# Two expert mixtures of an eight-layer network: rows fetched to slots through an inverse table, weights staged elsewhere

## The diff under test

Routing now also builds, for each slot, the number of the token that it holds. Comparisons mark each choice's lane (slot modulo 128) and tile (slot divided by 128) as one-hot rows in bfloat16, and a chain of small products sums them into a table; unused slots read row 0 and write to spare rows. The rows are written to DRAM in the order of tokens during routing, and the expert stage gathers slots from them, one indirect transfer a tile (20 and 23) into the tile in SBUF. A group of four tiles is turned when it has landed, between experts. In layer 3 ScalarE copies each tile's second weights to a fixed place; some register loads move from TensorE to ScalarE and VectorE; the products of the second bias move into the routing stage; the first weights load during the mixer's scans, into room that the mixer used before them, and the second in the normalisation.

```diff
 # route_slots (layer 2; gate_slots has the same with TT for NA and TJ for SJ)
+            sp.wait_ge(row_ready, 2)
+            for k in range(2):
...
+                sp.dma_start(rows[k * TOK:(k + 1) * TOK, :].rearrange("(t p) w -> p t w", p=P), XR[k][:, :, :]).then_inc(rows_set, 16)
...
+            pe.wait_ge(named_set, 2)
+            for n in range(NA):
+                pe.wait_ge(lanes_set, n // 8 + 1)
+                mm = pe.matmul(found[:, :, :].rearrange("p a j -> p (a j)"), atlane[:, n, :],
+                               named[:, n, :, :].rearrange("p a j -> p (a j)"), start=(n == 0), stop=(n == NA - 1))
+            mm.then_inc(found_ready, 1)
...
+            step.then_wait(dve, dve.tensor_tensor(attile[:, :, :], spread(tilef[:, :], grid),
+                                                  countj[:, :].unsqueeze(1).broadcast_to(grid), ALU.is_equal))
+            dve.tensor_tensor(named[:, :, 0, :], attile[:, :, :], spread(choice[:, :], grid), ALU.mult).then_inc(named_set, 1)
+            dve.tensor_scalar(named[:, :, 1, :], attile[:, :, :], token[:, :], None, ALU.mult).then_inc(named_set, 1)
+            part = [P, 8, P]
+            for q in range(NA // 8):
+                n = slice(8 * q, 8 * q + 8)
+                dve.tensor_tensor(atlane[:, n, :], spread(lanef[:, n], part), lane128[:, :].unsqueeze(1).broadcast_to(part),
+                                  ALU.is_equal).then_inc(lanes_set, 1)
+            dve.wait_ge(found_ready, 1)
...
 # expert_slots
-            for t in range(TT):
-                for k in range(2):
-                    pool.indirect_dma_start(slots, bass.IndirectOffsetOnAxis(ap=idx[:, k, t:t + 1], axis=0),
-                                            XR[k][:, t, :], None).then_inc(put, 16)
             for j in range(SJ):
+                pool.indirect_dma_start(XS[:, j, :], None, rows,
+                                        bass.IndirectOffsetOnAxis(ap=source[:, j:j + 1], axis=0)).then_inc(rows_in[j // 4], 16)
...
+            turn_rows(0)
             for e in range(NE):
                 up(e)
+                if e + 1 < NE and group_of(e + 1) > group_of(e):
+                    turn_rows(group_of(e + 1))
                 if e:
                     down(e - 1)
 # gate_slots
-            for e in range(NE):
-                sp.dma_start(W1[:, e * 512:(e + 1) * 512], d["f3_w1"][e * P:(e + 1) * P, :]).then_inc(w1_in, 16)
-            for e in range(NE):
-                sp.dma_start(W2[:, e * 512:(e + 1) * 512], d["f3_w2"][e * P:(e + 1) * P, :]).then_inc(w2_in, 16)
+            for j in range(TJ // 2):
+                acts.append(act.value_load(eid[0:1, j:j + 1], min_val=0, max_val=NE - 1))
...
 # expert_tiles
-            which = [pe.value_load(eid[0:1, j:j + 1], min_val=0, max_val=NE - 1) for j in range(TJ)]
...
-                    mm = pe.matmul(outp[j % 2][:, :], a[:, j % 2, c, :], W2[:, bass.ds(which[j] * 512 + c * P, P)],
+                    mm = pe.matmul(outp[j % 2][:, :], a[:, j % 2, c, :], w2s[:, j % 3, c * P:(c + 1) * P],
...
+            def fetch(j):
+                if j >= 3:
+                    act.wait_ge(out_ready, j - 2)
+                act.activation(w2s[:, j % 3, :], W2[:, bass.ds(which[j] * 512, 512)], ACT.Copy).then_inc(w2_set, 1)
...
                 if j + 2 < TJ:
+                    if j + 2 >= 10:
+                        name(j + 2)
                     fetch(j + 2)
 # l3_mixer, SyncE
             for q in range(3, ROWS):
                 b_row(q)
+                if q % 3 == 1 and q // 3 <= len(later[0]):
+                    dst, src = later[0][q // 3 - 1]
+                    sp.dma_start(dst, src).then_inc(later[1], 16)
```

More of the change, by code:

```diff
@@ L1834 @@
 SJ = SLOTS // P
-ROW = P + 2
+WROW = P + 1
+NA = 2 * TT
 YROWS = 2 * TOK + SLOTS
@@ L1858, in l2_moe, with route_slots @@
                                     (same, d["same16"]), (pickrow, d["pickrow"])], (wr, lg))
-            route_slots(nc, d, ident, lg, prio, digits, same, pickrow, XR, XS, idx, W, slots, Y, w_in, slots_set, y_set)
-        expert_slots(nc, x, ident, XR, XS, idx, W, slots, Y, w_in, slots_set, y_set)
-def route_slots(nc, d, ident, lg, prio, digits, same, pickrow, XR, XS, idx, W, slots, Y, w_in, slots_set, y_set):
+            route_slots(nc, d, ident, lg, prio, digits, same, pickrow, XR, XS, source, home, W, rows, Y, w_in, rows_set, y_set)
+        expert_slots(nc, x, ident, XR, XS, source, home, W, rows, Y, w_in, rows_set, y_set)
+def route_slots(nc, d, ident, lg, prio, digits, same, pickrow, XR, XS, source, home, W, rows, Y, w_in, rows_set, y_set):
     R = P // NE
@@ L1877, in route_slots @@
         cnt, flag = sb("cnt", [P, 1]), sb("flag", [P, 1])
-        tokid, dump, base = sb("tokid", [P, TT]), sb("dump", [P, 2, TT]), sb("base", [P, NE])
+        token, choice, base = sb("token", [P, 1]), sb("choice", [P, NA]), sb("base", [P, NE])
+        count128, countj = sb("count128", [P, P]), sb("countj", [P, SJ])
+        lane128 = sb("lane128", [P, P], BF16)
+        spot, lane, tile = (sb(n, [P, NA], I32) for n in ("spot", "lane", "tile"))
+        lanef, tilef = sb("lanef", [P, NA], BF16), sb("tilef", [P, NA])
+        atlane, attile = sb("atlane", [P, NA, P], BF16), sb("attile", [P, NA, SJ])
+        named = sb("named", [P, NA, 2, SJ], BF16)
+        spare, blank, number = sb("spare", [P, SJ]), sb("blank", [P, SJ]), sb("number", [P, SJ])
         kept2, prod2 = sb("kept2", [P, 2, TT, NE]), sb("prod2", [P, 2, TT, NE])
@@ L1904, in _ @@
                 sp.dma_start(y, zeros[:, :]).then_inc(y_set, 16)
[L1905 to L1908, removed]
+            sp.wait_ge(row_ready, 2)
+            for k in range(2):
+                if k:
+                    sp.wait_ge(copied, 1)
+                sp.dma_start(rows[k * TOK:(k + 1) * TOK, :].rearrange("(t p) w -> p t w", p=P), XR[k][:, :, :]).then_inc(rows_set, 16)
+            sp.wait_ge(rows_set, 32)
             sp.wait_ge(y_set, 32)
@@ new lines, in _ @@
+            step.mark(dve.tensor_scalar(lane[:, :], spot[:, :], P - 1, None, ALU.bitwise_and))
+            step.then_wait(dve, dve.tensor_scalar(tile[:, :], spot[:, :], 7, None, ALU.arith_shift_right))
+            step.mark(dve.tensor_copy(lanef[:, :], lane[:, :]))
+            step.then_wait(dve, dve.tensor_copy(tilef[:, :], tile[:, :]))
+            grid = [P, NA, SJ]
+            step.then_wait(dve, dve.tensor_tensor(attile[:, :, :], spread(tilef[:, :], grid),
+                                                  countj[:, :].unsqueeze(1).broadcast_to(grid), ALU.is_equal))
@@ L2048, in expert_slots @@
+            step.then_wait(dve, dve.scalar_tensor_tensor(home[:, :], number[:, :], -1.0, blank[:, :], ALU.add, ALU.add))
+def expert_slots(nc, x, ident, XR, XS, source, home, W, rows, Y, w_in, rows_set, y_set):
     FC = 4
+    OUTS = 3
     with ExitStack() as ctx:
@@ L2054, in expert_slots @@
         eo = sb("eo", [P, SJ, P])
-        home = sb("home", [P, SJ], I32)
         back = sb("back", [P, 2, TT, P])
         hid = [pb(f"hid{n}", [P, 512]) for n in range(4)]
-        outp = [pb(f"outp{n}", [P, 4, P]) for n in range(4)]
-        put, turned, turn_kept, home_set = sem("put"), sem("turned"), sem("turn_kept"), sem("home_set")
+        outp = [pb(f"outp{n}", [P, P]) for n in range(OUTS)]
+        turn = pb("turn", [P, 4, P])
+        turned, turn_kept = sem("turned"), sem("turn_kept")
         hid_ready, gate_done, act_ready = sem("hid_ready"), sem("gate_done"), sem("act_ready")
@@ L2087, in _ @@
         def _(sp):
[L2088 to L2091, removed]
             sp.wait_ge(sent, 16 * SJ)
@@ L2141, in _, with keep_turned @@
         def _(act):
-            for g in range(SJ // 4):
+            def keep_turned(g):
                 act.wait_ge(turned, g + 1)
[L2144 to L2149, removed]
+                act.activation(XT[:, g * 512:(g + 1) * 512], turn[:, :, :].rearrange("p a b -> p (a b)"), ACT.Copy).then_inc(turn_kept, 1)
+            keep_turned(0)
+            for e in range(NE):
+                for n in range(e * FC, (e + 1) * FC):
+                    act.wait_ge(hid_ready, n + 1)
+                    wait(act, act_ready, n - 1)
+                    act.activation(gate[:, n % 2, :], hid[n % 2 * 2][:, 0:CAP], ACT.Silu).then_inc(gate_done, 1)
+                if e + 1 < NE and group_of(e + 1) > group_of(e):
+                    keep_turned(group_of(e + 1))
         @block.vector
         def _(dve):
-            for g in range(SJ // 4):
-                dve.wait_ge(rows_in[g], 16)
-            dve.tensor_copy(home[:, :], XS[:, :, P + 1]).then_inc(home_set, 1)
             def mult(e):
@@ L2202, in l3_moe @@
         b1t = sb("b1t", [P, F3, TJ])
-        W1, W2 = sb("W1", [P, NE * 512]), sb("W2", [P, NE * 512])
+        W2 = sb("W2", [P, NE * 512])
         b2 = sb("b2", [NE, P])
-        slots = nc.dram_tensor("me3_slots", (TJ * P, ROW), F32, kind="Internal").ap()
+        rows = nc.dram_tensor("me3_rows", (TOK, P), F32, kind="Internal").ap()
```

(156 more changed lines are left out.)

159 lines of the change are left out of this document (81 added, 78 removed).

## What the kernel has to compute

```python
# layer 2 feed-forward: every expert keeps the 320 tokens of highest weight among those that chose it
# (two choices a token); a token's result is the weighted sum over the experts that kept it
hidden = silu(xn[tokens_of_e] @ wg[e]) * (xn[tokens_of_e] @ wu[e])     # 128 -> 512
y[tokens_of_e] += weight * (hidden @ wd[e])                            # 512 -> 128

# layer 3 feed-forward: one expert a token, all tokens kept
y[t] = relu(xn[t] @ w1[e] + b1[e]) @ w2[e] + b2[e]                     # 128 -> 512 -> 128
```

## The kernel as it stood

| what | before |
|---|---|
| time, median of 3 | 1985.84 us |
| the profiled execution | 1981.71 us, its span 1979.9 us |
| TensorE (PE) busy | 1519.4 us, 77% of the span |
| VectorE (DVE) busy | 1292.6 us, 65% |
| ScalarE (ACT) busy | 753.3 us, 38% |
| GpSimd (POOL) busy | 866.3 us, 44% |
| one VectorE reduce over 128x1024 float32 | 1220 ns |
| granted TensorE clock, mean of the span | 0.87 |

### Profiler output for the unedited kernel

One profiled execution on the slowest core, in us unless ns is written; L12 is line 12 of the kernel. 1 busy time (PEld: TensorE's weight loads), 2 busy tenths in 40 slices (PEclk: granted clock), 3 DMA queues, 4 the chain that ended last, 5 costly groups with the idle time before them and its releaser, 6 DMA issues. The chain is left out here.

```text
span 1979.9 us, 25385 instructions
## 1 busy us (share of the span) xinstructions
PE 1519.4 (77%) x8217; PEld 892.6 (45%) x8217; DVE 1292.6 (65%) x2913; ACT 753.3 (38%) x1153; POOL 866.3 (44%) x568
## 2 busy tenths in 40 slices
PE   3999999999899999999846779753229447677547
PEld 2554555555655555555623556533217212222447
DVE  5477777777667767777386544676503789989514
ACT  1444454454344545444335222321012364445112
POOL 0456655665446656565510100001143138898234
PEclk9899999999999999999779767875569768978758
DMA  1000000000000000000000000004120222211242
GB/s 53 6 1 6 5 5 5 5 5 6 1 6 6 5 5 5 0 5 0 1 13 0 7 6 10 20 0 181 26 62 21 59 68 81 84 66 53 33 139 74
DMA packets 47646, 56.36 MB, mean 28 GB/s; under 512 B 8769, under 2 KB 35034, under 8 KB 47314
## 3 DMA queue, kind: packets, MB, share of 16 engines
q1 hardware_dynamic: 44658, 49.40, 8.2%
q0 software_dynamic: 2912, 6.02, 0.9%
HBM read 42.85 MB, written 12.15 MB: 28 GB/s over the span
## 5 line engine op out<-in xcount | busy, mean ns | idle before, releaser
L486 ACT ACTIVATE l0a_E<-l0a_ring 128x1024 f32<-128x1024 f32 x192 | 150.4, 810 | 186.0 <-DVE l0a_scrap L892 178.9
L384 POOL TENSOR_TENSOR l0a_acc<-l0a_acc,l0a_E 128x1536 f32<-128x1536 f32 (+2 forms) x96 | 201.0, 2094 | 9.1
L2651 PE MATMUL mx_ysum<-mx_hst,main_ident 128*128 128x512 f32 x256 | 143.6, 697 | 41.2 <-POOL mx_hst L2770 34.2
L2785 POOL TENSOR_TENSOR mx_dBu<-mx_XI,mx_BB 128x1024 f32<-128x1024 f32 x64 | 139.5, 2207 | 47.8 <-DVE mx_DT L2825 47.8
L643 PE MATMUL l0a_agg<-l0a_E,l0a_VH 128*64 128x512 f32 (+3 forms) x768 | 150.8, 499 | 0.1
L643 PE MATMUL l0a_agg<-l0a_E,l0a_F 128*64 128x512 f32 (+3 forms) x768 | 149.1, 505 | 0.0
L887 DVE TENSOR_TENSOR l0a_ring<-l0a_ring,l0a_cap 128x256 f32<-128x256 f32 x128 | 55.0, 430 | 108.8 <-PE l0a_ring L633 108.8
L2754 ACT ACTIVATE mx_dA<-mx_DT,mx_A 128x512 f32<-128x512 f32 x128 | 87.7, 690 | 93.7 <-DVE mx_hst L2874 93.6
L925 DVE RECIPROCAL l0a_AT<-l0a_RB 128x128 f32<-128x128 f32 x128 | 111.9, 920 | 1.5
L2651 PEld LDWEIGHTS mx_ysum<-mx_hst,main_ident 128*128 128x128 f32 x256 | 54.8, 222 | 114.8 <-issue 56.1
L384 POOL TENSOR_TENSOR l0a_acc<-l0a_E 128x1792 f32<-128x1792 f32 x16 | 64.4, 4027 | 81.0 <-ACT l0a_E L486 81.0
(11 more groups left out here) (487 smaller groups left out, 3730.6 us busy)
## 6 DMA issues: line engine op xcount, KB each, us to landing
mx_BB<-mx_brows SPq DMA_DIRECT2D x32, 512.0 KB, 3.6
me_W<-in_f_w SPq DMA_DIRECT2D x16, 256.0 KB, 9.5
l0a_wp<-in_wqkv SPq DMA_DIRECT2D x16, 192.0 KB, 2.3
moe_Wg<-in_f_wg SPq DMA_DIRECT2D x8, 256.0 KB
moe_Wu<-in_f_wu SPq DMA_DIRECT2D x8, 256.0 KB
moe_Wd<-in_f_wd SPq DMA_DIRECT2D x8, 256.0 KB
moe_Y<-rt_zeros SPq DMA_DIRECT2D x2, 1024.0 KB, 10.8
e_back<-moe_Y SPq DMA_DIRECT2D x8, 256.0 KB, 4.6
```

What stands on the lines that cost most here:

```text
L384: pool.tensor_tensor(dst, src, E[:, :, ecol[jt]:ecol[jt] + w], ALU.add).then_inc(acc_done, 1)
L486: act.activation(E[:, :, at:at + n], pair(k % 2)[:, :, 0:n], ACT.Exp).then_inc(exp_done, 1)
L2651: mm = pe.matmul(ysum[h][:, c * 512:(c + 1) * 512], ident[:, :], hst[:, k % DEEP, c * 512:(c + 1) * 512], start=(n == 0), stop=(n == NS - ...
L2785: pool.tensor_tensor(dBu[:, k % DEEP, :], du_of(h, b), BB[:, q % 3, :], ALU.mult).then_inc(dBu_ready, 1)
```

## Expected

The prediction took GpSimd's queue of indirect transfers, with nothing beside it, to bound both expert stages. Savings of 27 us in layer 2 and 18 us in layer 3 sum to 45 us: 1941 us, 1927 to 1964 eight times in ten.

## Measured

The kernel now needs 2.5% less time.

The changed kernel took 1937.03 us, the median of 4 runs (1936.46 to 1941.01), against 1987.35 us (1979.84 to 1990.47, 4 runs) for the kernel before: a ratio of 0.9754, 95% interval 0.9731 to 0.9776, or 49 us less by that ratio (50.3 us between the medians). The profiled execution took 1941.01 us.

What follows compares the result with a forecast made beforehand.

Steps and rivals of the forecast that it cites:

- Layer 2, forecast 27 us: Layer 2's mixture: first expert product some 32 us earlier, about 5 us given back between experts, 27 us saved.
- The table was put at about 9 us: Layer 2's routing: four lane comparisons at no more than 1220 ns each, and smaller steps, about 9 us in all.
- Four gathers with their landing: Layer 2, ahead of the first expert: four gathers and their landing take about 8 us.
- one turned group: Layer 2, ahead of the first expert: turning one group of tiles takes 2 us.
- About 5 us were to be given back: Layer 2's experts: turning the other four groups between experts gives back about 5 us.
- Layer 3, forecast 18 us: Layer 3's mixture: last scatter, at 1966.76 before, comes near 1949, 18 us saved.
- 46 x 1.27 = 58 us: Layer 3's expert stage: 23 gathers and 23 scatters hold GpSimd for 58 us, to about 1945.
- some 2 us a tile: Layer 3's experts: VectorE, with register loads among its tiles, may run some 2 us a tile.
- what holds the end of layer 3's routing: Layer 3's routing: table and ScalarE's register loads fill the weight issues' time, so GpSimd's start, 1886.66 before, hardly moves.
- The rival that was feared: Mixer: eight weight loads each hold a B row back 6.5 us, 52 us lost, about 1993 us; called unlikely, slower 0.03.

## Looking back

### Why the prediction was right, and where a step of it was off

The forecast was 1941 us (1927 to 1964), 45 us faster; the measured time is 1937.03 us, 49 us faster by the ratio of the runs. In the profiles the two stages gave 44.4 us, which is the forecast's sum; where the further 5 us of the timed runs lie, the two profiles do not show, so nothing in the forecast accounts for them.

**The main cause.** Before, no expert started until every tile had been scattered, reloaded and turned; now GpSimd's transfers run beside the experts. When all groups were turned ahead of the experts again, with gathers, table and weights as changed, the kernel took 1974.51 us, 37.5 us above the changed kernel. Layer 2's stage then took 198.5 us (183.0 with overlap, 208.6 before) and layer 3's 129.1 us (110.2 and 129.0). So overlap carries about three quarters of the gain, all of layer 3's; the rest, 10 us of layer 2, is left when the overlap is gone, where 20 gathers and the table replace 32 scatters and a reload. That these few transfers are the cause of the 10 us was not tried by a run of its own.

**Layer 2, forecast 27 us, measured 25.6 in the profile; with layer 2's mixture alone changed, the kernel took 1960.05 us, a ratio of 0.9866.** The first expert product was to come 32 us earlier and came 31.9 us earlier, counted from the stage's start (100.8 us for 132.6). The terms held one by one. The table was put at about 9 us: the first transfer now starts 15.2 us behind routing's last product; before, the two lay 6.7 us apart (1419.60 and the row below), so the table costs 8.5 us. Four gathers with their landing were put at 8 us and took 7.7, one turned group at 2 us and took 1.8.

```profile
1426.27 1.20 POOL L2077 DMA_INDIRECT moe_slots<-moe_XR,moe_idx  x1 [57.57 <-POOLq L89]
```

About 5 us were to be given back by turning later groups between experts; 6.3 were. The forecast named only the turning. The trace puts 4.0 us of it ahead of the first output product: 13.4 us from the first expert product instead of 9.4, with one group turned in between, 0.60 us, and the first products at the lower clock (0.51 granted). So a term was missing, the clock, and it was small.

**Layer 3, forecast 18 us, measured 18.8; with layer 3's mixture alone changed, the kernel took 1967.68 us, a ratio of 0.9896.** The first expert product was put about 25.6 us earlier and came 24.6 us earlier. GpSimd was then to be held for 46 x 1.27 = 58 us, and its queue does run without a pause from 1867.59 to the last scatter, ended at 1925.74 + 0.97: 59.1 us. Here are its last gather, the first scatter, the twelfth and the last in GpSimd's timeline, each 0.30 us behind the end of the one before:

```profile
1895.92 0.94 POOL L2485 DMA_INDIRECT me_XS<-me_rows,me_source  x1 [0.30 <-issue]
1897.17 1.08 POOL L2489 DMA_INDIRECT me_Y<-e_eo,me_home  x1 [0.30 <-issue]
...
1911.40 0.97 POOL L2489 DMA_INDIRECT me_Y<-e_eo,me_home  x1 [0.30 <-DVE e_eo L2604]
...
1925.74 0.97 POOL L2489 DMA_INDIRECT me_Y<-e_eo,me_home  x1 [0.30 <-issue]
```

But the queue is not the only limit. The chain that ended last follows TensorE's products to 1909.10 and GpSimd's queue only from the scatter at 1911.40, which VectorE's tile released, and TensorE's last products end at 1923.1. The forecast gave VectorE some 2 us a tile; the experts took 2.04 us a tile (1.89 before), with TensorE waiting only once, 0.7 us ahead of its last products. So the two limits lie within some 3 us of each other, and which of them holds the end alone was not tried. TensorE's own register loads were a true cost: before, 5.9 us of them stood behind the reload, and with them put back into the changed kernel the stage took 115.3 us instead of 110.2, in one execution: 5.1 of the 18.8 us.

**The step that was off: what holds the end of layer 3's routing.** The forecast had the table and ScalarE's register loads fill the time that the weight issues had filled, so that GpSimd's start would hardly move. It moved 2.7 us later (38.5 us after the stage's start for 35.8), and not for that reason. With ScalarE's register loads taken out it started at 38.3 us, and with the weight issues put back into routing at 38.5 us. The timeline of the changed kernel points to the second bias's products, which the change moved into routing:

```profile
1860.52 0.82 PE L2360 MATMUL g_found<-g_named,g_atlane 128*128 128x46 bf16 x16
1861.38 0.18 DVE L2451 TENSOR_SCALAR g_blank<-g_found 128x23 f32<-128x23 f32 x1 [2.38 <-PE g_found L2360]
...
1862.08 0.17 DVE L2456 SCALAR_TENSOR_TENSOR me_home<-g_number,g_blank 128x23 int32<-128x23 f32 x1
...
1864.78 1.09 ACT L2374 ACTIVATE me_shift<-g_moved 128x512 f32<-128x512 f32 x2 [3.43 <-issue]
```

VectorE stands 2.38 us for the table's products, which queue on TensorE behind those of the bias; the table is then ready at 1862.25, but ScalarE's last copies of the bias's products end at 1865.87, and only then does the next stage begin. In all five profiled kernels with layer 3's new code GpSimd's first transfer follows the end of that last copy by 1.72 or 1.73 us; before, it followed the last weight issue by 1.67. That the bias's products are the cause is read from this order and was not tried by a run.

**The rival that was feared, B rows held back in the mixer by the weight loads, 52 us,** did not come. The mixer took 298.4, 299.0, 300.3 and 301.5 us in four kernels with the loads, and 298.5, 299.0 and 299.6 in three without.

### What to carry to other kernels

When a queue of small transfers stands ahead of a stage and the stage can work on a part of them, turn the direction of the indexing so that each transfer fills one tile of the consumer, and start at the first group: the early start was worth 37.5 us here, in layer 3 even with more transfers at the front than before (23 for 16). Then count the queue once more from its new start to its last transfer, since it may set the end itself. Work moved out of a stage may end up on the path of the stage in front, as the timeline has it here for the bias's products (2.7 us): look at what that stage's end waits for before placing it.

### What the runs showed of the hardware

An indirect transfer of 128 rows costs GpSimd's queue the same 1.25 to 1.3 us as a gather from DRAM or as a scatter to it. From issue to landing the scatters took 2.2 to 2.4 us (medians of the groups in these kernels), the gathers 2.5 to 2.8 us. In the gathers unused slots all read the same row; whether that lengthens the landing was not tried. The Trainium skill's page "DMA: Bandwidth & Descriptors", section "Anatomy of one DMA — SWDGE (gpsimd) path", gives a fit of 2.0 us and bytes/436e3 for a transfer that GpSimd issues, an estimate of 2.15 us for 64 KB; the scatters' 2.2 to 2.4 us are near it, the gathers' 2.5 to 2.8 us lie above.

TensorE's granted clock after a wait differed for the same products. In the changed kernel's layer 2 (view by windows; the granted clock is the third column from the end), with one group turned after 10.4 us of idle time, the clock stayed at the lower level (0.51, 1.2 GHz) for the first products, which took 1.27 us a pair, and then rose (1.00, 2.4 GHz), with 0.70 us a pair:

```profile
1444.00:1453.00 9.00, 7.52 (x17) 4.91 (x18) 0.97 (x2) 2.75 (x4) 6.87 (x8) 0.51 0.32 61
1453.00:1460.00 7.00, 6.31 (x26) 4.04 (x25) 2.40 (x5) 2.78 (x6) 5.17 (x7) 1.00 0.26 47
```

In the profile before it was at 1.00 from the first expert product on, after five groups had been turned; with layer 3's change alone, whose layer 2 is the code of before, it was 0.72 in the 10 us that hold the first products. That execution's layer 2 took 3.2 us longer than in the kernel before, 2.0 of them between the first expert product and the first output product (11.4 us for 9.4).
